# VectorE reads a group's block number one message sooner, ahead of the message's last products

**Profile.** The page is one execution under the profiler, slowest core; times in us unless marked ns, Lnnn a source line. Parts: engine busy times, 40 slices in busy tenths (PEclk is TensorE's granted clock), DMA queues, the critical chain, the costliest instruction groups (busy, mean ns, idle before and its releaser), DMA issues. The chain is left out here.

```text
span 2125.1 us, 33065 instructions
## 1 busy us (share of the span) xinstructions
PE 1704.5 (80%) x7969; PEld 1139.0 (54%) x7969; DVE 1778.9 (84%) x4668; ACT 1233.2 (58%) x3310; POOL 1579.6 (74%) x1624
## 2 busy tenths in 40 slices
PE   6488888888888888778787787778878877887887
PEld 6355555555555555445454455455555555555555
DVE  8778888888888888877887887888888888888887
ACT  6556656656665666555555455556556556555654
POOL 7677777777777777777777777777777777777773
PEclk9788888888888888888889888889999999999899
DMA  7432333333233323222222222222332332333232
GB/s 226 101 71 65 77 78 75 68 77 78 69 74 77 77 65 78 63 56 54 58 58 53 57 57 57 59 62 65 78 78 65 77 78 69 73 78 77 62 78 59
DMA packets 347683, 155.59 MB, mean 73 GB/s; under 512 B 237983, under 2 KB 322048, under 8 KB 347584
## 3 DMA queue, kind: packets, MB, share of 16 engines
q0 software_dynamic: 50016, 102.51, 18.2%
q1 hardware_dynamic: 296938, 51.75, 13.7%
q10 hardware_dynamic: 630, 0.29, 0.0%
HBM read 134.27 MB, written 20.15 MB: 73 GB/s over the span
## 5 line engine op out<-in xcount | busy, mean ns | idle before, releaser
L974 POOL DMA_INDIRECT lin_g<-lin_table,src_ix x1563 | 1530.6, 979 | 505.2 <-issue 424.2
L1161 ACT ACTIVATE lin_sh<-lin_g,harm 128x128 f32<-128x128 f32 x1563 | 483.1, 389 | 185.4 <-DMA lin_g<-lin_table,src_ix 185.1
L1034 PE MATMUL ps_near<-msg,onehot 128*64 128x257 f32 x3126 | 473.7, 445 | 1.8 <-DVE msg L1427 1.8
L1022 PE MATMUL ps_w<-w,h 128*128 128x256 f32 x1566 | 441.0, 424 | 0.0
L1022 PEld LDWEIGHTS ps_w<-w,h 128*128 128x128 f32 x1566 | 388.3, 267 | 89.4 <-issue 27.9
L1044 PE MATMUL ps_sums<-near_sums,far_hot 128*128 128x257 f32 x520 | 189.8, 451 | 280.4 <-DVE agg L1478 280.0
L1171 ACT ACTIVATE key_all<-ps_w 128x768 f32<-128x768 f32 x261 | 211.5, 810 | 264.9 <-PE ps_w L1022 264.9
L1003 PE MATMUL ps_h<-rbf,w 32*128 32x192 f32 x1044 | 269.2, 382 | 106.5 <-DVE rbf L1371 105.9
L1034 PEld LDWEIGHTS ps_near<-msg,onehot 128*64 128x64 f32 x3126 | 228.4, 155 | 208.5 <-issue 145.7
L1387 DVE TENSOR_TENSOR lin_sh<-lin_g,ps_meta 128x576 f32<-128x576 f32 (+1 forms) x261 | 196.7, 754 | 133.8 <-DMA lin_g<-lin_table,src_ix 128.9
L1003 PEld LDWEIGHTS ps_h<-rbf,w 32*128 32x128 f32 x1044 | 183.4, 206 | 194.8 <-issue 153.0
(11 more groups left out here) (174 smaller groups left out, 1639.5 us busy)
## 6 DMA issues: line engine op xcount, KB each, us to landing
lin_g<-lin_table,src_ix POOLq DMA_INDIRECT x1563
dist_in<-in_edge_weight SPq DMA_DIRECT2D x67, 96.0 KB, 3.4
lin_table<-lin_out SPq DMA_DIRECT2D x24, 256.0 KB, 2.4
x_in<-in_x SPq DMA_DIRECT2D x24, 256.0 KB
skip_table<-x_in SPq DMA_DIRECT2D x24, 256.0 KB
xq<-in_x SPq DMA_DIRECT2D x23, 256.0 KB, 4.0
harm<-in_edge_attr SPq DMA_DIRECT2D x66, 48.0 KB, 3.2
x_in<-skip_table SPq DMA_DIRECT2D x8, 256.0 KB, 3.0
```

Of the source, the lines that this page charges most:

```text
L974: pool.indirect_dma_start(slot_tiles(s, u)[rows, t, :], None, lin_table, bass.IndirectOffsetOnAxis(ap=src_ix[rows, s.phase, u, col:col + 1 ...
L1022: mm = pe.matmul(ps_w[:, 2 * j * P:(2 * j + 2) * P], cols[:, j, :], w3[:], start=True, stop=True)
L1034: mm = pe.matmul(ps_near[half * NEAR:(half + 1) * NEAR, 0:MSG + 1], onehot[:, u, t, :], msg[:, u % 2, t, :], start=(j == 0), stop=(j == PA ...
L1161: last = act.activation(lin_sh0[:, u % 2, j, :], slot_tiles(s, u)[:, j, :], ACT.Copy, scale=harm[:, s.phase, u, harm_col(j):harm_col(j) + 1])
```

**Timings so far.**

| | before |
|---|---|
| median of 3 runs | 2126.74 us |
| the profiled execution | 2126.9 us |
| its span | 2125.1 us |
| VectorE (DVE) busy | 1778.9 us (84%) |
| TensorE (PE) busy | 1704.5 us (80%) |
| GpSimd (POOL) busy | 1579.6 us (74%) |
| ScalarE (ACT) busy | 1233.2 us (58%) |
| granted TensorE clock, mean | 0.87 |

**Computes.**

```python
h = jnp.maximum(_layernorm(x, axis=-1), 0.0)
# per node: two linear maps of h, sc (kept for the end) and l1 (gathered by the edges)
weight = silu(silu(rbf(d) @ fc_w1 / sqrt(8)) @ fc_w2 / sqrt(64)) @ fc_w3 / sqrt(64)
w00, w01, w10, w11 = jnp.split(weight, 4, axis=1)
gs, gv = l1_s[edge_src], l1_v[edge_src]
o00 = w00 * gs * sh0
o01 = w01[:, :, None] * gs[:, :, None] * sh1[:, None, :]
o10 = w10[:, :, None] * gv * sh0[:, :, None]
o11 = w11 * (jnp.einsum('ecm,em->ec', gv, sh1) / jnp.sqrt(3.0))
# per node: mean of the messages of its edges, a linear map, a tanh gate
agg = segment_sum(messages, edge_dst, num_segments=N) / cnt
out = x + sc + tanh(agg_s @ alpha_w * ...) * (agg @ lin2 * ...)
```

**Patch.** The read of the block number leaves `accumulate` and becomes `block_at`, which is called for the next addition after `products` and `columns` and ahead of `late`. The register is handed on to the next `accumulate`. Nothing else on any engine is changed.

```diff
+                        def block_at(i, u):
+
+                            g = i * SLOTS + OFFSET[u] // GROUP
+                            return dve.value_load(blk_i[0:1, bass.ds(g, 1)], min_val=0, max_val=NBLK - 1)
+
-                        def accumulate(i, u):
+                        def accumulate(i, u, blk):
                             n = i * SLOTS + u
                             g = i * SLOTS + OFFSET[u] // GROUP
-                            blk = dve.value_load(blk_i[0:1, bass.ds(g, 1)], min_val=0, max_val=NBLK - 1)
                             dve.wait_ge(sums_ready, n + 1)
                             dve.wait_ge(agg_ready, n + 1)
...
                             for u in range(SLOTS):
                                 if u > 1:
-                                    accumulate(i, u - 2)
+                                    accumulate(i, u - 2, blk)
-                                elif not isinstance(i, int) or i > 0:
-                                    accumulate(i - 1, SLOTS - 2 + u)
+                                elif i > 0:
+                                    accumulate(i - 1, SLOTS - 2 + u, blk)
                                 if not last or u < SLOTS - 1:
                                     products(s, u + 2)
                                     columns(s, u + 2)
+                                if u > 0:
+                                    blk = block_at(i, u - 1)
+                                elif i > 0:
+                                    blk = block_at(i - 1, SLOTS - 1)
                                 late(s, u + 1)
...
-                        accumulate(ITERS - 1, SLOTS - 2)
-                        accumulate(ITERS - 1, SLOTS - 1)
-                        accumulate(ITERS, 0)
+                        accumulate(ITERS - 1, SLOTS - 2, blk)
+                        accumulate(ITERS - 1, SLOTS - 1, block_at(ITERS - 1, SLOTS - 1))
+                        accumulate(ITERS, 0, block_at(ITERS, 0))
```

More of the change, by code:

```diff
@@ L1493, in _, with body @@
                         columns(turn_of(0), 1)
-                        def body(s, share=False, early=False, finish=False, last=False):
+                        def body(s, blk=None, share=False, early=False, finish=False, last=False):
                             i = s.i
@@ L1523, in body @@
                                     early_alphas(n, 0)
-                        body(turn_of(0), share=True)
+                            return blk
+                        blk = body(turn_of(0), share=True)
                         for i in range(1, 1 + STEPS):
-                            body(turn_of(i), share=True)
+                            blk = body(turn_of(i), blk, share=True)
                         for i in range(1 + STEPS, EARLY0):
-                            body(turn_of(i))
+                            blk = body(turn_of(i), blk)
                         for i in range(EARLY0, ITERS - 1):
-                            body(turn_of(i), early=True, finish=i > EARLY0)
-                        body(turn_of(ITERS - 1), finish=True, last=True)
-                        accumulate(ITERS - 1, SLOTS - 2)
-                        accumulate(ITERS - 1, SLOTS - 1)
-                        accumulate(ITERS, 0)
+                            blk = body(turn_of(i), blk, early=True, finish=i > EARLY0)
+                        blk = body(turn_of(ITERS - 1), blk, finish=True, last=True)
+                        accumulate(ITERS - 1, SLOTS - 2, blk)
+                        accumulate(ITERS - 1, SLOTS - 1, block_at(ITERS - 1, SLOTS - 1))
+                        accumulate(ITERS, 0, block_at(ITERS, 0))
         with ExitStack() as st:
```

**Outcome.** The kernel needs nearly the same time, 0.34% more.

The change makes the kernel slower: 2133.68 us at the median of 37 runs against 2127.04 us at the median of 37 runs of the kernel before, ratio 1.0034 (95% interval 1.0025 to 1.0042). The ratios of this document are estimated over all runs and aren't the quotients of the two medians beside them. Single runs of one kernel spread over some 15 us, so the 7 us are a shift of the middle, not of each run. The profiled execution took 2134.37 us, its span 2132.6 us; that of the kernel before took 2126.9 us. Each kernel was profiled once.

The account below looks back on a forecast made before the run. GpSimd's gathers were taken to bound the kernel, with VectorE following. From 2126.7 us, 14 us of GpSimd's idle time and 2 us behind the last gather come off, giving 2111 us, range 2102 to 2124.

Parts of the forecast that it names:

- the read leaves VectorE idle: In the old place, the read's wait leaves VectorE idle ahead of 217 additions, 101.7 us in all.
- hidden behind the reduction: In its new place the read runs beside the 0.81 us reduction; over 80 of 102 us of idle go.
- GpSimd sets the end: 1563 gathers, 1530.6 us busy and at least 469 us between them, fill 2000 of the stage's 2028 us.
- VectorE then waits for gathers instead: Most of VectorE's removed idle is off the path and becomes waits for gathers, already 128.9 us.
- 14 us of GpSimd's idle time beyond its fixed gap: Of 36 us idle beyond 0.30 us per gather, 22 us can shorten; 14 us were taken as gain.
- 2 us behind the last gather: At the kernel's end, after the last gather, 2 us were expected to go.
- the gathers' busy time unchanged: The forecast time took nothing off or onto the gathers' 1530.6 us busy.
- the whole forecast gain: The time expected to go from the whole kernel, 16 us.
- collisions of gathers with VectorE: Gathers collide more often with VectorE's work; a fifth more of 55 us gives 2138 us; chance of slower 0.05.

**Why the prediction was wrong.**

The main cause of the measured 7 us: six gathers a group, issued by GpSimd one after another, set the end, and a gather that starts while VectorE runs a product with both operands in SBUF takes up to 0.6 us longer than its usual 0.944 us. The sum of this, the stretch, was 55.1 us in the kernel before. The change moves VectorE against the gathers, and the stretch rises to 62.1 us: their busy time goes from 1530.6 to 1537.6 us, and from first to last gather the kernel takes 7.7 us longer.

Where the stretch doesn't rise, the same change pays. With the products' second operand in PSUM no gather is stretched (1476.5 and 1477.0 us busy), and the change makes the kernel 15.8 us faster (2107.44 to 2091.60 us). With one instruction that takes 0.20 us of VectorE's turn moved from ahead of these products to behind them the stretch is 37.1 us without the early read and 34.9 us with it, and the change makes the kernel 13.2 us faster (2119.29 to 2106.10 us). So the read isn't slow in its new place; what it lets VectorE do fits the gathers worse.

The stretch is the smaller part of the miss, though. The kernel after is 23 us slower than the 2111 us forecast: 7 us are stretch, which the sum had put at nothing; some 15 us are idle time of GpSimd that was to go and didn't; the rest is the end of the kernel. The split is read from one profile of each kernel.

- That the read leaves VectorE idle, and that this can be hidden behind the reduction: right. The idle time ahead of the additions fell from 101.7 to 1.4 us.
- That GpSimd sets the end, and that VectorE then waits for gathers instead: right. These waits rose from 128.9 to 263.1 us, from 137 to 228 groups.
- That 14 us of GpSimd's idle time beyond its fixed gap would go, and 2 us behind the last gather, with the gathers' busy time unchanged: this is the step that failed, in both terms. The busy time rose by 7.0 us. The idle time went from 505.2 to 505.9 us, and the end of the kernel got 0.5 us shorter, not 2. The gain is real where the gathers aren't stretched: there idle time falls by 12.8 us (534.2 to 521.4 us), and with the 0.20 us instruction moved by 7.1 us (509.2 to 502.1 us). In the kernel after GpSimd's waits for TensorE's sums grew, from 23.6 us in 62 waits to 40.2 us in 101, and its other waits shrank by nearly as much. Why stays open. A cost of the early read itself is one candidate: with the block number read in both places the time was 2131.61 us beside 2128.74 (ratio 1.0009, 0.9995 to 1.0022) and GpSimd's idle time 512.9 us. Another is stalls in which VectorE waits for a gather, so that TensorE gets its next input late.

The timeline of the kernel after from 324 us on:

```profile
325.03 1.64 PE L1003 MATMUL ps_h<-rbf,w 32*128 32x192 f32 x4 [4.26 <-DVE rbf L1371]
...
326.60 1.65 PE L1012 MATMUL ps_h<-h,w 128*128 128x384 f32 x2
...
329.00 0.94 POOL L974 DMA_INDIRECT lin_g<-lin_table,src_ix  x1 [1.73 <-PE ps_h L1012]
```

Windows of the same stretch: us, TensorE busy (instructions), granted clock as a share of full, DMA share, GB/s.

```profile
321.00:325.00 4.00, 0.00 (x0) 0.98 0.19 49
325.00:331.00 6.00, 5.97 (x13) 0.50 0.17 44
```

- TensorE does nothing for 4 us and then works at a granted clock of 0.50, the 1.2 GHz level; the two matmuls of layer 2 take 1.65 us, where they take 0.91 us at full clock, and the gather that waits for them is 1.4 us late. All waits of TensorE for the radial basis rose from 105.9 to 155.4 us. But the kernel before has such stalls too: from 120 us on, each kernel has ten waits of a gather of over 1 us, 12.1 us in sum before and 12.3 us after, and GpSimd's waits for these matmuls didn't grow (34.9 to 33.9 us). So such stalls don't explain by themselves where the gain went.
- That collisions of gathers with VectorE would rise by a fifth, 11 us, with the kernel at 2138 us: named as the strongest way to the other side, with a chance of 0.05. The mechanism was the right one; the stretch rose by an eighth, 7.0 us. The trace before held the needed fact: 55 us of stretch, three quarters of it (41.5 us) in gathers that start during one VectorE line, the first of these products (L1419). It should have been asked which line, and how often the change would put the two together. A term of 55 us, larger than the whole forecast gain, deserved more than 5%.
- The range, 2102 to 2124 us, was too narrow for the same reason: letting `late`, the last products of a message, start 0.20 us sooner without any change of work made the kernel after some 28 us faster, and the kernel before some 8 us.

Which phase VectorE and GpSimd settle in isn't derived here: each waits for the other, and my forecast for the moved instruction, with gathers held still, failed for the kernel before (70 us of stretch forecast, 37.1 measured). Shown is that the sign of the change turns when the stretch is taken away or the phase is moved. Not shown is why the kernel after has just 7 us more stretch, nor why its idle time doesn't fall beside it.

**What to carry to other kernels.**

Idle time that is taken from an engine off the critical path can become a new phase against the engine that sets the end, a new distance between the starts of their instructions; before counting on a gain, see whether instructions of the two lengthen each other (minimum, median and mean duration of one line tell: 922, 944 and 979 ns here) and which partner line they meet. A filler that adds work is a poor test of a phase (0.46 us more in each group took this kernel to 2168.66 us, though its stretch fell), moving an existing instruction a better one. A result of 7 us whose sign turns with a move of 0.2 us is no verdict on the idea itself: here the early read pays as soon as VectorE's last products start 0.2 us sooner, and both together are 1% faster than the kernel before.

**What the runs showed of the hardware.**

An indirect gather issued by GpSimd takes 0.944 us (median of 1563); started 0.02 to 0.2 us behind the start of a 0.75 us VectorE product of two SBUF operands, it takes 1.44 us at the mean (29 gathers of the kernel after), and started 0.1 to 0.6 us ahead of it, 0.94 us (75 gathers). With one of the operands in PSUM and the same length of the product it takes 0.94 us in either case. The Trainium skill says in "SBUF — State Buffer", Who interferes with whom, that a VectorE instruction with two SBUF inputs contends with a GpSimd instruction that reads SBUF; the runs agree. The Trainium skill also says in "SBUF — State Buffer", Summary: rules for kernel authors, that of such a pair the second to issue is blocked until the first has finished. For VectorE as the first that fits. For a gather as the first the measurement differs: the 198 products of the kernel after that start while a gather is under way take 0.752 us at the mean, the 63 others 0.749 us. So a gather seems to need what the two share only for a short time near its start.

The register read took VectorE up to 0.85 us from the instruction issued ahead of it, with 0.47 us of idle time at the mean of 217 additions. With a 0.81 us reduction running beside it 1.4 us of idle time were left in all.
